# Rings of 16 row tiles and 8 results in an expert loop, and reordered steps of a WKV layer and a router

## The chip, the cores and the metric

The kernel runs on one core of one Trainium2 chip. A core has TensorE (PE in the profile), which does matmuls and transposes into PSUM; VectorE (DVE); ScalarE (ACT), which applies functions, each from a set of tables that has to be loaded; GpSimd (POOL); and SyncE (SP), which here only issues DMAs. The engines run their own instruction lists in order and wait for each other through semaphores. The metric is the device time of one execution in microseconds (us). The kernel before has a median of 520.93 us over 3 runs (518.31 to 520.94).

## The reference

Two blocks of a token mixer and a feed-forward layer, on x and a context of 8 sequences x 128 tokens x 256 features, float32:

```python
x = x + xattn0(ctx, ctx, layernorm(x))      # convolution along time, 16 heads of 8
x = x + ffn0(layernorm(x))                  # shared part + 16 experts of width 176, 6 chosen
x = x + wkv(k=layernorm(x), v=ctx)          # recurrence over the 128 tokens of a sequence
h = w_norm * rms_normalize(layernorm(x))    # second router works on this
x = x + layernorm(x) + routed(h) + sigmoid(h @ w_shared_gate) * shared(h)
# routed: logits = h @ w_router (32 experts), softmax, top 4 of 32 with their weights,
#   tokens sorted by expert, at most 128 rows for each expert,
#   y_e = (silu(h_e @ w_gate_e) * (h_e @ w_up_e)) @ w_down_e   (width 176), scaled, added back
# shared: the same gated form with width 704
```

## The kernel before

**Units.** The first feed-forward layer and the shared part of the second are cut into chunks of 128 hidden columns. The 8 sequences are two halves of 4 (512 tokens). A unit is one chunk for one half: units 0 to 24 are the first layer for half 0, 25 to 49 for half 1, 50 to 55 the shared part of the second layer for half 0, 56 to 61 for half 1. A unit is `gate_up(n)` on TensorE (24 matmuls of 512 columns, since each product is made of three, with operands split into a high and a low part), silu on ScalarE, for routed chunks a product with the token's weight on POOL (`weighted`), the product with the up half on VectorE (`hidden`), rounding to the high part on ScalarE (`round_hidden`), the low part on VectorE (`hidden_rest`), and `down(n)` on TensorE (12 matmuls of 256 columns). ScalarE also rounds each weight chunk (`round_chunk`), POOL loads low parts of weights back (`load_low`).

**Order by hand.** Each engine's list is a loop over units with `if n == ...` lines that put steps of the next layer between units, followed by a stretch (units 50 to 61) written out step by step. So half 0 goes through the WKV layer beside units 27 to 47, and half 1 through it beside units 50 to 55. The steps are: `differences(h)` on TensorE, `steps_out`, `gap_parts`, `powers`, `raised` and `reciprocal` on ScalarE, `gaps` (a scan), `excess`, `weights_sum`, `denominator`, `numerator`, `correction`, `quotient` on VectorE; then `tokens_out(h)` (transposes back, TensorE), `add_pairs`, `half_statistics`, `d_variance`, on ScalarE `d_deviation`, on VectorE `d_input`, `d_normal`; then `d_features(h)` (transposes), `d_features_out` on ScalarE, `d_features_rest` on VectorE, and `router(h)` (matmuls), `logits_out` on ScalarE, `largest` (row maximum, VectorE), `softmax_powers` (Exp, ScalarE), `choose` and `select` (softmax, top 4, VectorE). With both halves chosen, `queue_counts` counts tokens for each expert on TensorE, `positions` and `picks` follow on VectorE, `one_hot_act` and `one_hot_vec` build one-hot matrices, `tables(k)` on TensorE turns them into row lists, and `tables_out` frees the expert loop.

**Expert loop.** For each of 32 experts j: POOL gathers 128 rows by index into slot j % GR of XG (`gather`), TensorE transposes them (`rows_t`), ScalarE and VectorE split them (`round_rows`, `rows_rest`), TensorE multiplies with gate and up weights (`expert_gate_up`), ScalarE and VectorE make the hidden rows, TensorE transposes them and multiplies with the down weights (`expert_down`), ScalarE scales into slot j % RING of Y (`result_out`), and POOL scatters Y into DRAM rows (`scatter`). Gathers run ahead of scatters on POOL's list:

```python
for j in range(GAHEAD):
    gather(j)
for j in range(NT1):
    if j + GAHEAD < NT1:
        gather(j + GAHEAD)
    scatter(j)
```

`gather(j)` waits for the transpose of row tile j - GR; `result_out(j)` waits for the scatter of result j - RING. Each slot has its own semaphore. Weights come ahead by SP: gate and up weights in 8 pairs of experts, down weights in two groups of 4. After the loop SP loads the 4 planes of results (1 MB each, plane k holds each token's k-th chosen expert; plane 0 can be loaded once experts 0 to 28 are scattered, plane 1 after 29, plane 2 after 30, plane 3 after all), VectorE adds them for 6 sequences and POOL for 2, and SP stores.

**Memory.** XG, the one-hot matrices and Y share one area with the WKV layer's tensors.

The functions that the diff touches:

## Time and profile before

| | us |
|---|---|
| median of 3 runs | 520.93 |
| profiled execution | 523.96 |
| its span | 522.2 |
| TensorE busy | 430.1 |
| VectorE busy | 354.6 |
| ScalarE busy | 259.5 |
| POOL busy | 217.1 |

The mean clock granted to TensorE was 0.923 of full speed. How to read it: the span goes from the first to the last instruction; a share of busy time is an average over stages with different limits (the convolution up to about 70 us, units up to about 404, the expert loop up to about 496, the adds and the store to the end), so each stage has to be read by itself. A name such as PE PS L1545 is TensorE writing PSUM at line 1545 of the kernel (`gate_up`); L1564 is `down`, L1595 `differences`, L1606 `tokens_out`, L1613 `d_features`, L1625 `router`, L1633 `queue_counts`, L1644 `tables`, L1690 `expert_down`, L956 `result_out`, L768 `gather`, L774 `scatter`.

### The profile page before, as it was taken

What the parts mean: (1) busy time and instruction counts of PE and PEld (TensorE: products, weight loads), DVE (VectorE), ACT (ScalarE), POOL (GpSimd) and SP (SyncE); (2) the same over time, 40 slices, a digit from 0 to 9 for tenths busy, and PEclk for the clock granted to TensorE, in tenths of its full rate; (3) what the DMA queues carried; (4) which work ended last, traced back from release to release, by engine and by line L of the source; (5) the groups of instructions that cost most, each with busy time, mean ns of one, the idle gap of its engine ahead of it and who ended that gap; (6) DMA issues with size and microseconds to landing.
All of it is one profiled execution on the core that took longest, in us unless ns stands there. A gap on an engine that the chain in (4) does not pass through costs nothing.

```text
span 522.2 us, 7109 instructions
## 1 busy us (share of the span) xinstructions
PE 430.1 (82%) x2284; PEld 359.6 (69%) x2284; DVE 354.6 (68%) x613; ACT 259.5 (50%) x471; POOL 217.1 (42%) x211
## 2 busy tenths in 40 slices
PE   0799818999999999999999999396799889988800
PEld 0444308788888888888888888285698778877600
DVE  4799983647878764665977837898965756655244
ACT  1211024544555444589663746953563677776400
POOL 3399821024333341343544450003006477775343
PEclk9999965999999999999999999786899999998855
DMA  8880011199999997686979855139614488754282
GB/s 297 282 309 0 0 28 34 27 374 353 334 338 305 305 317 254 203 242 201 283 243 247 241 171 158 60 114 258 269 56 138 126 286 272 225 167 126 84 302 81
DMA packets 44397, 105.85 MB, mean 203 GB/s; under 512 B 6066, under 2 KB 13371, under 8 KB 43528
## 3 DMA queue, kind: packets, MB, share of 16 engines
q1 hardware_dynamic: 35096, 82.52, 48.5%
q0 software_dynamic: 8400, 22.67, 14.1%
q8 instruction: 19, 0.31, 0.2%
q10 hardware_dynamic: 864, 0.19, 0.2%
q14 instruction: 18, 0.15, 0.1%
HBM read 82.90 MB, written 22.74 MB: 202 GB/s over the span
## 4 chain that ended last, share of the span: by engine, by line
PE 50%; DVE 10%; DMA 9%; ACT 8%; issue 4%; POOL 2%; SPq 1%; DVEq 0%; ACTq 0%; POOLq 0%
PE PS L1545 24%; PE PS L1564 13%; DMA y_rows<-AREA,DST 6%; PE PS L1690 3%; PE PS L1668 3%; PE PS L1644 1%; DVE X L1508 1%; PE PS L1574 1%; POOL AREA L768 1%; DMA WRAW<-in_wall 1%; DMA ROWS<-y_rows 1%; PE PS L1625 1%; DMA MIX<-cw_rows 1%; DVE HLO L1099 1%; ACT HHI L848 1%
## 5 line engine op out<-in xcount | busy, mean ns | idle before, releaser
L1099 DVE TENSOR_TENSOR HLO<-HF,HHI 128x512 fp32r<-128x512 f32 x62 | 67.6, 1090 | 63.9 <-ACT HHI L848 61.8
L1545 PE MATMUL PS<-XHI,WHI 128*128 128x512 f32 x248 | 100.8, 406 | 10.1 <-ACT WHI L827 8.9
L757 POOL TENSOR_TENSOR MIX<-SGF,MIX 128x512 f32<-128x512 f32 x44 | 59.0, 1341 | 108.2 <-ACT SGF L842 66.7
L1545 PE MATMUL PS<-XLO,WHI 128*128 128x512 f32 x248 | 99.6, 402 | 0.0
L1545 PE MATMUL PS<-XHI,WLO 128*128 128x512 f32 x248 | 98.9, 399 | 0.0
L842 ACT ACTIVATE SGF<-PS 128x512 f32<-128x512 f32 x62 | 37.0, 597 | 98.0 <-PE PS L1545 97.9
L1564 PE MATMUL PS<-WHI,HHI 128*128 128x256 f32 x248 | 72.1, 291 | 4.9 <-DVE HLO L1099 4.9
L1564 PE MATMUL PS<-WHI,HLO 128*128 128x256 f32 x248 | 70.8, 285 | 0.0
L1564 PE MATMUL PS<-WLO,HHI 128*128 128x256 f32 x248 | 70.8, 285 | 0.0
L1545 PEld LDWEIGHTS PS<-XHI,WHI 128*128 128x128 f32 x248 | 48.4, 195 | 19.5 <-ACT WHI L827 9.1
L1545 PEld LDWEIGHTS PS<-XHI,WLO 128*128 128x128 f32 x248 | 48.1, 194 | 10.8
L1564 PEld LDWEIGHTS PS<-WHI,HHI 128*128 128x128 f32 x248 | 47.9, 193 | 9.4 <-DVE HLO L1099 7.4
L1545 PEld LDWEIGHTS PS<-XLO,WHI 128*128 128x128 f32 x248 | 48.4, 195 | 8.1
L768 POOL DMA_INDIRECT AREA<-xn_rows,SRC x32 | 34.9, 1091 | 43.6 <-DVEq L1349 32.4
L827 ACT ACTIVATE WHI<-WRAW 128x768 fp32r<-128x768 f32 x62 | 51.7, 836 | 1.4 <-DMA WRAW<-in_wall 1.4
L750 POOL DMA_DIRECT2D WLO<-low_parts x37 | 21.1, 570 | 69.0 <-PE PS L1564 67.9
L1564 PEld LDWEIGHTS PS<-WLO,HHI 128*128 128x128 f32 x248 | 48.1, 194 | 1.8
L1564 PEld LDWEIGHTS PS<-WHI,HLO 128*128 128x128 f32 x248 | 48.0, 194 | 0.0
L848 ACT ACTIVATE HHI<-HF 128x512 fp32r<-128x512 f32 x62 | 38.7, 625 | 14.5 <-DVE HF L1092 14.4
L774 POOL DMA_INDIRECT y_rows<-AREA,DST x32 | 34.3, 1072 | 23.7 <-ACT AREA L956 16.9
L1690 PE MATMUL PS<-MIX,AT 88*128 88x256 f32 x128 | 34.8, 395 | 10.1 <-ACT AT L928 10.1
L311 POOL TENSOR_TENSOR KV<-ROWS 128x1024 f32<-128x1024 f32 x16 | 30.8, 1942 | 16.6 <-PE PS L412 9.1
(210 smaller groups left out, 798.4 us busy)
## 6 DMA issues: line engine op xcount, KB each, us to landing
WRAW<-in_wall SPq DMA_DIRECT2D x62, 384.0 KB, 4.5
WLO<-low_parts POOLq DMA_DIRECT2D x37, 384.0 KB, 4.6
low_parts<-WLO SPq DMA_DIRECT2D x25, 384.0 KB, 4.5
MIX<-in_w SPq DMA_DIRECT2D x8, 704.0 KB
ROWS<-in_w SPq DMA_DIRECT2D x8, 704.0 KB, 7.5
y_rows<-ZR SPq DMA_DIRECT2D x16, 256.0 KB, 8.3
MIX<-cw_rows SPq DMA_DIRECT2D x16, 256.0 KB, 5.5
ROWS<-y_rows SPq DMA_DIRECT2D x3, 1024.0 KB, 5.6
```

The lines of the kernel that those rows point to most:

```text
L311: nc.gpsimd.tensor_tensor(KV[:, h % KVR, :, :, :], c.rearrange("p n (i o) -> p n i o", o=1).broadcast_to([P, KT * NB, HD, HD]), c.rearrang ...
L750: nc.gpsimd.dma_start(WLO[:, n % WLR, :], low_dram[source(n)]).then_inc(low_in[n % WLR], 16)
L757: nc.gpsimd.tensor_tensor(SGW[:, n % 2, :], SGF[:, n % 2, :], CWB[:, x % CWR, :], ALU.mult).then_inc(f_weighted, 1)
L768: nc.gpsimd.indirect_dma_start(XG[:, j % GR, :], None, xn_dram, bass.IndirectOffsetOnAxis(ap=SRC[:, j:j + 1], axis=0)).then_inc(gathered[j ...
L774: nc.gpsimd.indirect_dma_start(y_dram, bass.IndirectOffsetOnAxis(ap=DST[:, j:j + 1], axis=0), Y[:, j % RING, :], None, bounds_check=K1 * N ...
L827: nc.scalar.activation(WHI[:, n % WCH, :], WRAW[:, n % RAW, :], ACT.Copy).then_inc(w_rounded, 1)
L842: nc.scalar.activation(SGF[:, n % 2, :], PS[:, b_gate + n % 2, :], ACT.Silu).then_inc(f_silu, 1)
L848: nc.scalar.activation(HHI[:, n % 3, :], HF[:, n % 2, :], ACT.Copy).then_inc(f_hhi, 1)
L1099: nc.vector.tensor_tensor(HLO[:, n % 3, :], HF[:, n % 2, :], HHI[:, n % 3, :].bitcast(F32), ALU.subtract).then_inc(f_hlo, 1)
L1545: last = nc.tensor.matmul(PS[:, bank, :], low(w, n)[:, col:col + P], a[:, k, half(h), :].rearrange("p b t -> p (b t)"), start=(m == 0), st ...
L1564: last = nc.tensor.matmul(out_, a[:, n % 3, t * P:(t + 1) * P], low(w, n)[:, KT * 2 * P:], start=(c == 0 and t % 2 == 0 and m == 0), stop= ...
L1690: last = nc.tensor.matmul(PS[:, b_dn + j % 2, 0:C], AT[:, j % 2, k, :], W2_1[:, j % WR2, k, :], start=(k == 0), stop=(k == 1))
```

## The change

- GR from 8 to 16 (slots for gathered row tiles), GAHEAD from 10 to 16 (gathers issued before the first scatter), RING from 4 to 8 (result slots). Gathers and scatters share semaphores in pairs: gathers 2p and 2p + 1, scatters 2p - 1 and 2p; so `rows_t(j)` waits for both gathers of its pair and `result_out(j)` for the pair (j - RING + 1) // 2. XG now lies over the one-hot matrices of the tables.
- Three semaphores are dropped by counting on others (`p_summed`, `d_square`).
- Half 0: `tokens_out`, `add_pairs`, `half_statistics`, `d_deviation`, `d_input`, `d_normal`, `d_features` and its copies, and `router` one unit earlier on each engine; `largest` and `choose` on VectorE and `softmax_powers` on ScalarE after unit 48's steps; `select(0)` on VectorE between the rest of hidden 49 and `hidden(50)`.
- Half 1: `gap_parts(2)` ahead of `silu_step(53)`; `hidden_rest(53)` behind the quotients; `tokens_out(1)` ahead of `gate_up(55)`; `add_pairs(1)` to `d_normal(1)` right after `hidden(54)`; `d_features(1)` and `router(1)` ahead of `down(54)` and `down(55)`; Exp's table loaded ahead of `logits_out(1)`; `queue_counts` ahead of `gate_up(57)`; `add_shared(0)` behind `hidden_rest(56)`.

```diff
-GR = 8
-GAHEAD = 10
-RING = 4
+GR = 16
+GAHEAD = 16
+RING = 8
...
-        gathered = [sem(f"gathered{i}") for i in range(GR)]
-        scattered = [sem(f"scattered{i}") for i in range(RING)]
+        gathered = [sem(f"gathered{i}") for i in range(GR // 2)]
+        scattered = [sem(f"scattered{i}") for i in range(RING // 2)]
...
+        def wait_scattered(eng, p):
+
+            eng.wait_ge(scattered[p % (RING // 2)],
+                        32 * (p // (RING // 2) + 1) - 16 * (p % (RING // 2) == 0) - 16 * (p == NT1 // 2))
...
-                    for r in range(RING):
-                        sp.wait_ge(scattered[r], 16 * ((E1 - K1 + k + 1 + RING - 1 - r) // RING))
+                    for p in range((NT1 - K1) // 2 + 1 - RING // 2 if k == 0 else 0, (NT1 - K1 + k + 1) // 2 + 1):
+                        wait_scattered(sp, p)
                     sp.dma_start(back[k], yv[k]).then_inc(back_first if k < K1 - 2 else back_next, 16)
-                for r in range(RING):
-                    sp.wait_ge(scattered[r], 16 * ((NT1 + RING - 1 - r) // RING))
+                wait_scattered(sp, NT1 // 2)
...
                         XG[:, j % GR, :], None, xn_dram,
-                        bass.IndirectOffsetOnAxis(ap=SRC[:, j:j + 1], axis=0)).then_inc(gathered[j % GR], 16)
+                        bass.IndirectOffsetOnAxis(ap=SRC[:, j:j + 1], axis=0)).then_inc(gathered[j // 2 % (GR // 2)], 16)
 
                 def scatter(j):
                     gp.wait_ge(yout, j + 1)
                     nc.gpsimd.indirect_dma_start(
                         y_dram, bass.IndirectOffsetOnAxis(ap=DST[:, j:j + 1], axis=0),
                         Y[:, j % RING, :], None, bounds_check=K1 * NTOK - 1,
-                        oob_is_err=False).then_inc(scattered[j % RING], 16)
+                        oob_is_err=False).then_inc(scattered[(j + 1) // 2 % (RING // 2)], 16)
...
                     act.wait_ge(dn, j + 1)
-                    if j >= RING:
-                        act.wait_ge(scattered[j % RING], 16 * (j // RING))
+                    if j >= RING - 1:
+                        wait_scattered(act, (j - RING + 1) // 2)
                     nc.scalar.activation(Y[:, j % RING, :], PS[:, b_dn + j % 2, 0:C], ACT.Copy,
                                          scale=WS[:, j:j + 1]).then_inc(yout, 1)
 
@@ -1001,12 +1006,13 @@
                         nc.scalar.preload_act_table_set("natural_log_exp_and_others")
                         reciprocal(0)
                         reciprocal(1)
-                    if n == 45:
+                    if n == 44:
                         d_deviation(0)
-                    if n == 47:
+                    if n == 46:
                         d_features_out(0)
-                    if n == 49:
+                    if n == 48:
                         logits_out(0)
+                        softmax_powers(0)
                 for n in (50, 51):
                     silu_step(n)
                     round_hidden(n - 1)
@@ -1016,8 +1022,8 @@
                 round_hidden(51)
                 steps_out(2)
                 steps_out(3)
+                gap_parts(2)
                 silu_step(53)
-                gap_parts(2)
                 gap_parts(3)
                 nc.scalar.preload_act_table_set("natural_log_exp_and_others")
                 powers(2)
@@ -1029,18 +1035,18 @@
                 raised_power(3)
                 reciprocal(2)
                 round_chunk(54)
-                softmax_powers(0)
                 round_hidden(53)
                 reciprocal(3)
                 round_chunk(55)
                 silu_step(54)
+                round_chunk(56)
+                round_hidden(54)
+                d_deviation(1)
                 silu_step(55)
-                round_hidden(54)
+                round_chunk(57)
+                d_features_out(1)
                 round_hidden(55)
-                round_chunk(56)
-                round_chunk(57)
-                d_deviation(1)
-                d_features_out(1)
+                nc.scalar.preload_act_table_set("natural_log_exp_and_others")
                 logits_out(1)
                 softmax_powers(1)
                 silu_step(56)
@@ -1416,18 +1422,22 @@
                     if n == 41:
                         quotient(0)
                         quotient(1)
+                    if n == 42:
+                        add_pairs(0)
                     if n == 43:
-                        add_pairs(0)
-                    if n == 44:
                         half_statistics(0, c_added)
                         d_variance(0)
+                    if n == 44:
+                        d_input(0)
                     if n == 45:
-                        d_input(0)
+                        d_normal(0)
                     if n == 46:
-                        d_normal(0)
-                    if n == 47:
                         d_features_rest(0)
+                    if n == 48:
+                        largest(0)
+                        choose(0)
                 hidden_rest(NUB - 1)
+                select(0)
                 hidden(50)
                 add_units(1)
                 half_statistics(1, f_added)
@@ -1441,7 +1451,6 @@
                 hidden(52)
                 excess(2)
                 excess(3)
-                largest(0)
                 hidden(53)
                 weights_sum(2)
                 denominator(2)
@@ -1450,31 +1459,29 @@
                 denominator(3)
                 numerator(2)
                 numerator(3)
-                hidden_rest(53)
                 correction(2)
                 correction(3)
                 quotient(2)
                 quotient(3)
+                hidden_rest(53)
                 hidden(54)
-                hidden(55)
-                hidden_rest(54)
-                hidden_rest(55)
                 add_pairs(1)
                 half_statistics(1, c_added)
                 d_variance(1)
                 d_input(1)
                 d_normal(1)
-                choose(0)
+                hidden_rest(54)
+                hidden(55)
                 d_features_rest(1)
-                add_shared(0)
+                hidden_rest(55)
                 largest(1)
-                select(0)
                 choose(1)
                 select(1)
                 hidden(56)
                 positions()
                 picks(0)
                 hidden_rest(56)
+                add_shared(0)
                 picks(1)
                 one_hot_vec(1)
                 hidden(57)
@@ -1639,14 +1646,14 @@
                     if k % 2:
                         pe.wait_ge(d_onehot, k // 2 + 1)
                     else:
-                        pe.wait_ge(d_onehot_act, k // 2 + 1)
+                        pe.wait_ge(d_onehot_act, (NB + 1) * (k // 2 + 1))
                     for i in range(NB):
                         last = nc.tensor.matmul(tab, OHA[:, k % 2, i, :], OHB[:, k % 2, i, :],
                                                 start=(k == 0 and i == 0), stop=(k == K1 - 1 and i == NB - 1))
                     last.then_inc(d_table, 1)
 
                 def rows_t(j):
-                    pe.wait_ge(gathered[j % GR], 16 * (j // GR + 1))
+                    pe.wait_ge(gathered[j // 2 % (GR // 2)], 32 * (j // GR + 1))
                     if j >= 2:
                         pe.wait_ge(xgl, j - 1)
                     else:
@@ -1698,11 +1705,11 @@
                         factors_out()
                     if n == 28:
                         differences(0)
-                    if n == 43:
+                    if n == 42:
                         tokens_out(0)
+                    if n == 46:
+                        d_features(0)
                     if n == 47:
-                        d_features(0)
-                    if n == 48:
                         router(0)
                     if n == NCH:
                         down(NCH - 1)
@@ -1720,16 +1727,16 @@
                 down(51)
                 gate_up(54)
                 down(52)
+                tokens_out(1)
                 gate_up(55)
                 down(53)
-                tokens_out(1)
+                d_features(1)
+                router(1)
                 down(54)
                 down(55)
-                d_features(1)
-                router(1)
                 gate_up(56)
+                queue_counts()
                 gate_up(57)
-                queue_counts()
                 gate_up(58)
                 down(56)
                 tables(0)
```

## Rows read from the trace of the kernel before

**Rows 1.** Page, part 1: busy us, share of the span, instructions by engine.

```profile
PE 430.1 (82%) x2284; PEld 359.6 (69%) x2284; DVE 354.6 (68%) x613; ACT 259.5 (50%) x471; POOL 217.1 (42%) x211
```

**Rows 2.** Busy time by stretch: us, each engine's busy us, clock, DMA share, GB/s.

```profile
330.00:340.00 10.00, 3.06 (x7) 2.49 (x8) 9.11 (x12) 9.74 (x19) 0.00 (x0) 0.64 0.22 69
...
350.00:360.00 10.00, 4.55 (x31) 3.98 (x29) 9.34 (x34) 3.35 (x6) 3.83 (x6) 0.83 0.86 229
...
420.00:430.00 10.00, 7.69 (x47) 6.86 (x46) 5.32 (x11) 6.58 (x17) 7.87 (x8) 1.00 0.90 286
```

**Rows 3.** ScalarE's waits from 400 us on: total us, times, longest.

```profile
ACT AREA L956 <- DMA y_rows<-AREA,DST: 11.1, 5, 2.8
```

**Rows 4.** Timelines of VectorE and TensorE at 274 us: start, us, instruction.

```profile
273.93 1.67 DVE L1219 SCALAR_TENSOR_TENSOR AREA<-AREA 128x512 f32<-128x512 f32 x1
...
274.18 0.28 PE L1564 MATMUL PS<-WHI,HHI 128*128 128x256 f32 x1
```

**Rows 5.** Timelines of VectorE and TensorE, and selection and choice by stretch.

```profile
315.19 1.29 DVE L1150 TENSOR_TENSOR X<-PS,X 128x512 f32<-128x512 f32 x2 [1.19 <-PE PS L1564]
...
320.19 1.38 DVE L1170 TENSOR_SCALAR ROWS<-X,MV,RSTD 128x256 f32<-128x256 f32 x4
...
321.88 1.95 PE L1595 MATMUL PS<-DIFF,ROWS 128*128 128x128 f32 x16
...
363.50:366.30 2.80, 2.58 (x10) 0.50 1.05 366
...
366.30:368.35 2.05, 1.86 (x11) 0.85 1.03 423
```

**Rows 6.** VectorE's timeline, 341 to 350 us.

```profile
341.41 0.68 DVE L1099 TENSOR_TENSOR HLO<-HF,HHI 128x512 fp32r<-128x512 f32 x1
...
348.95 1.28 DVE L1226 TENSOR_TENSOR X<-PS,X 128x512 f32<-128x512 f32 x2
```

**Rows 7.** Timelines of three engines, chain of waits, busy time; 356 to 398 us.

```profile
356.14 1.50 PE L1613 MATMUL PS<-IDENT,ROWS 128*128 128x128 f32 x8 [4.05 <-DVEq L1251]
...
359.04 3.59 PE L1625 MATMUL PS<-GATE,ROWS 128*128 128x33 f32 x16 [1.40 <-ACT XHI L896]
...
370.27 0.70 PE L1633 MATMUL PS<-SEL,UPPER 128*128 128x256 f32 x2
...
360.53 1.65 DVE L1263 SCALAR_TENSOR_TENSOR X<-PS,SIG,X 128x256 f32<-128x256 f32 x4
...
363.03 1.28 ACT L905 ACT_TABLE_LOAD   x1
...
396.00 1.43 PE PS L1564 x12
...
397.43 2.75 PE PS L1545 x12
...
377.00:380.50 3.50, 3.40 (x15) 0.52 0.00 0
```

**Rows 8.** Timelines of POOL and ScalarE in the loop, chain of waits.

```profile
402.40 0.95 POOL L768 DMA_INDIRECT AREA<-xn_rows,SRC  x1 [0.30 <-issue]
...
414.50 1.53 POOL L768 DMA_INDIRECT AREA<-xn_rows,SRC  x1 [0.30 <-PE PS L1655]
...
471.97 0.97 POOL L768 DMA_INDIRECT AREA<-xn_rows,SRC  x1 [0.30 <-issue]
...
411.89 0.47 ACT L956 ACTIVATE AREA<-PS,WS 128x256 f32<-128x256 f32 x1
...
416.44 0.47 ACT L956 ACTIVATE AREA<-PS,WS 128x256 f32<-128x256 f32 x1
...
494.92 0.47 ACT L956 ACTIVATE AREA<-PS,WS 128x256 f32<-128x256 f32 x1 [1.22 <-PE PS L1690]
...
418.94 9.38 DMA y_rows<-AREA,DST
```

**Rows 9.** Chain of waits at the loop's end.

```profile
492.25 5.86 DMA y_rows<-AREA,DST
```

17 lines of the change are left out of this document (9 added, 8 removed).

## The prediction

> **What bounds the kernel now.** I read the page first, then the busy time by stretch, the waits, the timelines around the moved steps, and the chain of waits. The page shows TensorE busy 82% of the span [rows 1]. That average hides four stages. Up to about 318 us TensorE has no gap in steady units: whatever is put in front of it there costs its full length. From 320 to 380 us, where the second half of the tokens passes through the WKV layer and its routing, TensorE is busy only 3.06 and 4.55 us of 10 in the two stretches shown [rows 2]: there a chain through ScalarE and VectorE decides. From 404 to 496 us the expert loop runs. It has two limits. Undisturbed, one expert takes 2.27 us (results 0 and 2 start at 411.89 and 416.44). But POOL, which issues one gather and one scatter for each expert, needs more: the gathers that start at 414.50 and 471.97 are 20 pairs apart, 2.87 us each [rows 8]. With only 4 result buffers ScalarE must wait until a scatter 4 experts back has landed; those waits total 11.1 us in 5 places [rows 3]. After 496 us come the adds of the expert results and the store, which the change does not shorten.
>
> **The change part by part.** All sums are against the profiled execution's own 523.96 us (span 522.2); the median of the three runs shown is 520.93, 3.0 us less, and I take the differences over to it unchanged.
>
> *Transposes of the first half one unit earlier.* TensorE would start them at the end of gate/up 42, 274.18, where it now starts a down step. They need the second quotient, which ends at 273.93 + 1.67 = 275.60 [rows 4]. Nothing ahead of it on VectorE changes, so TensorE waits 1.4 us. No cover: the units that follow are gapless. The later steps of that half (statistics, deviation, normalizing, transposes, router) each move by one unit and keep their distance from one another. **+1.4 us** (0.4 to 1.6: 0.4 if the quotient took the 0.68 of a product of that shape elsewhere [rows 6]).
> The Trainium skill, page SBUF — State Buffer, section Who interferes with whom, says that a VectorE instruction with two SBUF inputs and a GpSimd instruction that reads SBUF exclude each other for the whole instruction. The trace agrees: this two-input operation took 1.67 us [rows 4], another of its shape 0.68 [rows 6]. By that rule the two-input operations of the choice below could be stretched the same way; by rows alone the term stays as given.
>
> *Choice of the first half beside units 48 and 49.* On ScalarE the two exponentials now sit between silu of 48 and of 49, and each change of function costs a table load of 1.28 us [rows 7]: one to Exp, one back. Silu 49 can start when the gate half of unit 49 is done; the two loads, the wait for the row maximum on VectorE and the two exponentials end about 0.7 us after it would have. VectorE runs the 11 operations of the choice (2.05 us [rows 5]) before it may take the rest of hidden 48. Down 48 waits for that rest. Today it is just in time (no gap). I take **+1.1 us** (0 to 2.6, both table loads).
>
> *Selection of the first half ahead of hidden 50.* Its 10 operations up to the ranks take 2.80 us [rows 5]. VectorE now waits 1.19 us before it adds units at 315.19; so that add comes 1.6 us late. Behind it hang statistics, deviation and the rows whose last one ends at 320.19 + 1.38 = 321.57; TensorE takes their differences at 321.88, 0.3 us later [rows 5]. So 1.3 us, less 0.1 where the delay of the term before hides a part: **+1.2 us** (0 to 1.9).
> So the second half starts its WKV part 3.7 us late.
>
> *Second half, WKV.* Gap parts 2 ahead of silu 53 fill 0.3 us in which ScalarE is idle; ScalarE is then busy without a break until it has rounded chunk 54, for which TensorE waits through most of 330 to 340 [rows 2]. −0.3. The rest of hidden 53 moves behind the quotients: −0.6 (its 0.68 less the overlap with the next [rows 6]). The transposes back now come right after the quotients instead of after gate/up 55 and down 53; VectorE's add of the pairs starts when rest 53 and hidden 54 are through, 346.2 instead of 348.95 [rows 6]. TensorE then has 1.2 us without work at 344, but it isn't late for anybody. From the add on the chain is the old one (statistics, deviation, normalizing, ending just before 356.14): it ends at 353.2, **−2.85 us**, and the transposes of the features start then instead of at 356.14, the router at 356.1 instead of 359.04 [rows 7].
>
> *From router to queue counts.* Old: router 3.59 us at half clock, then gate/up 56 and 57, queue counts at 370.27, because VectorE still had the choice and selection of the first half, the add of the shared part and those of the second half to do, and ScalarE loaded Exp's table (1.28) between logits and exponentials [rows 7]. New: these are gone from between or preloaded, so VectorE would be ready 5.3 us after the router (about 1.4 for logits, maximum and exponentials, 2.05 choice [rows 5], 1.9 of the selection's 2.80 up to the chosen set). TensorE, though, now runs down 54, down 55 and gate/up 56 first. At 2.4 GHz a down step is 1.43 us and a gate/up 2.75 [rows 7], the two downs some 2.95 together with the router's drain. If the clock is half for all of it but gate/up 56: 356.1 + 3.5 + 5.6 + 2.75 = 368.0, shift −2.3. If it has recovered by the router's end: 359.6 + 2.95 + 2.75 = 365.3, shift −5.0. If it never falls: −6.7. The clock was back 3.5 us after work resumed at 377.01 [rows 7], which is nearest to the middle case; I take **−4.7 us** for the whole second half (−2.3 to −6.7), the 2.85 above included. The shared add (four operations) now stands between rest 56 and the second picks; its cover is that the first table waits for ScalarE's one-hot, which hangs on the first picks, ahead of the add, and the second table comes a table's length later. If that cover fails, its 1.65 us [rows 7] come back (in the range). Tables, gathers and loop start all shift alike.
>
> *The loop.* 16 gathers go out before the first scatter, where 10 did and then POOL idled for free slots and for the first result. The eighth starts at 402.40 and takes 0.95 + 0.30 [rows 8]; at 1.27 each the seventeenth starts at 413.8, and scatter 0 at 415.1 (old basis). Scatter m then starts at 415.1 + 2.87 m up to m = 15; from there no gathers are left and a scatter takes 1.3. Result j wants to start at 411.89 + 2.27 j. With pairs of buffers on one semaphore an odd j needs scatter j − 7. Worst is j = 21: scatter 14 starts at 455.3, result 21 at 459.6, so ScalarE waits L − 4.3 us, L being the time to landing: 9.38 us in the longest case of the chain [rows 8], 5.86 at the end of the loop [rows 9]. I take 7.5, near their middle, for a stall of 3.2 (1.6 to 5.1 by the two). Result 31 then starts at 411.89 + 70.4 − 0.9 (without gathers and weights left to round, the last three steps are 0.3 us shorter each) + 3.2 = 484.6 against 494.92: **−10.3 us** (−5.8, with L = 12, to −11.9). What is late next is POOL and TensorE nearly together: POOL alone would reach scatter 31 at 415.1 + 15 × 2.87 + 16 × 1.33 = 479.4.
>
> *Tail.* The load of the second choice's rows now waits for scatter 30 too, since it shares a semaphore with 29. Scatter 29 took 5.86 us to land and the load started then [rows 9]; scatter 30 is issued one expert later, about 2 us, but then lands faster, as the 1 MB load that ran beside scatter 29 is through: **+0.5 us** (0 to 2).
>
> Sum: 1.4 + 1.1 + 1.2 − 4.7 − 10.3 + 0.5 = −10.8: 523.96 − 10.8 = 513.2 profiled, 520.93 − 10.8 = **510.1 us** as the median.
>
> **The rivals.**
> A, the front gives more than it gets: the late half stays at half clock (−2.3) and the shared add is uncovered (+1.65). Then 3.7 − 2.3 + 1.65 = +3.05 in front, −10.3 + 0.5 behind: −6.8, 514.2. For it: TensorE's 2.8 us of idle before the features, when 4.05 us before brought the clock down. Chance 0.23.
> B, the clock stays up: 3.7 − 6.7 − 10.3 + 0.5 = −12.8, 508.1. For it: in 420 to 430 TensorE had 2.3 us without work and the clock stayed at 1.00 [rows 2]. Chance 0.15. The Trainium skill, page TensorE: Matmul & The Clock Gate, Part 1, has the monitor run freely, not in step with the kernel; by that the same gap may fall either way from run to run. The trace has both cases (1.99 us of idle before 377.01, and the clock at 0.52 after it [rows 7]).
> C, scatters land later as traffic is denser (DMA share is already 0.90 early in the loop [rows 2]): L = 12, stall 7.7, loop −5.8; in all −6.3, 514.6. Against it: six more of the gathers go out where the share is lower. Chance 0.13.
> D, slower than before: a pair on POOL grows to p, as issuing beside more outstanding transfers costs POOL more, and the loop is POOL's. Scatter 31 then starts at 436.4 + 15 p; today about 496.2. With the rest at −0.5 it decides from p = 4.0 on; at p = 4.6 it is +9.2 in the loop and 529.6 in all. Its nearest row is the 1.53 of one gather [rows 8], which with 0.30 twice over would be 3.7. Against it: 20 pairs at 2.87. Chance 0.04.
> E, the deeper rings change nothing, as another wait (weights of either layer) takes the place: loop −1, in all −1.5, 519.4. Against it: between the ring stalls the loop runs at 2.27 with every load on time. Chance 0.05.
> The forecast: 0.40.
>
> **How the numbers follow.** Less than 0.5% (2.6 us) a measurement of this kernel can't tell from no change. Faster are forecast, A, B and C, 0.91, of which 0.01 is kept back: 0.90. Within: E and the edges, 0.06. Slower: 0.04. The range goes from 505.5 (B, with the loop's far end and the smaller early terms) to 516.0 (A or C, with each a part of the other); D, E and the far ends left out are some 2 in 10.
>
> **What would show it.** Right: a TensorE gap of about 1.4 us ahead of the first transposes; differences some 3.7 us later than 321.88; the second half's normalized rows at about 353.2 + 3.7; queue counts near 369; ScalarE's waits for scatters down from 11.1 to about 3 us; POOL without a break from the first gather to scatter 15; the clock near 1.00 through the loop; result 31 some 11 us earlier than 494.92. Wrong: pairs on POOL well over 2.9 us, ScalarE waiting over 5 us for scatters, or experts that wait for weights.

## The result and the profile after

The changed kernel has a median of **514.86 us** over 9 runs (512.36 to 517.12), the kernel before one of 520.93 over 9 (518.16 to 529.39); the ratio is 0.9867, 95% interval 0.9835 to 0.9898. So it is faster, by 6 to 7 us where 10.8 were forecast; 514.86 lies in the range and is closer to the rivals A (514.2) and C (514.6) than to the forecast of 510.1. The profiled execution took 512.71 us, its span is 510.5.

Page, part 1, of the changed kernel: busy us of each engine, share of the span and instructions. It answers to [rows 1].

```profile
PE 423.7 (83%) x2284; PEld 355.3 (70%) x2284; DVE 353.5 (69%) x613; ACT 262.8 (51%) x474; POOL 220.5 (43%) x211
```

The instructions of TensorE are as many as before; it is 6.4 us less busy at a mean granted clock of 0.927 against 0.923. To see where the time went I measured every stage from the end of gate/up 42, the last point that the change doesn't touch. It is reached at 274.34 us before and at 271.71 after, so 2.6 us of the profiled difference of 11.7 us of span belong to the unchanged part. (The end is that of the last matmul's row. Where down 42 follows at once it starts 0.16 us before that end, at 274.18; the prediction and the expectations count the old order from there, so their figures for it are 0.15 higher than those below.)

| us, from the end of gate/up 42 | before | before, 2nd trace | after | after, 2nd trace |
|---|---|---|---|---|
| differences of half 1 | 47.54 | 47.55 | 51.28 | 51.28 |
| feature transposes of half 1 | 81.80 | 81.33 | 82.86 | 82.87 |
| queue counts | 95.93 | 95.93 | 97.93 | 97.47 |
| first row transposes of the loop | 129.54 | 129.26 | 130.94 | 130.45 |
| from there to result 31 | 91.04 | 91.24 | 79.90 | 80.35 |
| from result 31 to the end | 27.28 | 27.94 | 27.95 | 28.07 |

The second traces are of two runs described below; that of before is of one of its slow executions (526.36 us), so its stages are compared and not its total.

Timeline of TensorE in the changed kernel: start, us, line, operation, out<-in, count, and in brackets the idle time before it and what ended it. These answer to [rows 4, 5, 7].

```profile
273.00 1.09 PE L1613 MATMUL PS<-IDENT,AREA 128*128 128x128 f32 x8 [1.29 <-DVE AREA L1225]
...
308.53 0.39 PE L1571 MATMUL PS<-WHI,HHI 128*128 128x256 f32 x1 [1.04 <-DVE HLO L1105]
...
322.99 2.05 PE L1602 MATMUL PS<-DIFF,ROWS 128*128 128x128 f32 x16 [0.47 <-DVEq L1179]
...
354.57 1.97 PE L1620 MATMUL PS<-IDENT,ROWS 128*128 128x128 f32 x8 [2.97 <-DVEq L1257]
...
357.94 3.60 PE L1632 MATMUL PS<-GATE,ROWS 128*128 128x33 f32 x16 [1.39 <-ACT XHI L901]
...
369.64 0.59 PE L1640 MATMUL PS<-SEL,UPPER 128*128 128x256 f32 x2
...
377.58 0.36 PE L1571 MATMUL PS<-WHI,HHI 128*128 128x256 f32 x1 [1.42 <-DVE X L1269]
```

The 1.29 is the wait for the second quotient, the 1.04 down 48's wait for the rest of hidden 48. The differences start at 322.99; 51.28 − 47.54 = 3.74 us later than before, counted from the same point. The late half starts its features at 354.57 after 2.97 us of idle, and the router after 1.39 more.

Chain of waits of the changed kernel in the same stretch (start, us, what), then the busy time by stretch (us, busy us of each engine, clock, DMA share, GB/s):

```profile
357.94 3.60 PE PS L1632 x16
361.53 5.28 PE PS L1571 x24
366.81 2.99 PE PS L1552 x12
...
375.78 1.66 DVE X L1269 x4
```

```profile
354.00:366.00 12.00, 10.03 (x46) 9.66 (x47) 7.10 (x24) 5.83 (x10) 4.34 (x6) 0.50 0.81 230
...
362.00:366.00 4.00, 4.00 (x21) 4.00 (x21) 3.25 (x17) 1.69 (x3) 0.53 (x1) 0.50 0.79 241
...
420.00:430.00 10.00, 10.00 (x64) 9.38 (x63) 7.45 (x14) 8.65 (x23) 8.17 (x7) 1.00 0.98 291
```

The chain runs through TensorE without a break from the router to the queue counts, and TensorE runs at 1.2 GHz: downs 54 and 55 are the 24 matmuls of 5.28 us, where two down steps at full clock would be 2.86 [rows 7]. In the loop the clock stays at 1.00 until its last result, and TensorE has no gap in 420 to 430, where it had 2.3 us [rows 2]. The loop of before did not stay at full clock; its last 20 us by stretch, in the same columns:

```profile
470.00:480.00 10.00, 9.71 (x53) 8.82 (x51) 5.74 (x10) 6.03 (x15) 6.46 (x7) 0.86 0.53 153
480.00:490.00 10.00, 8.38 (x41) 7.67 (x42) 3.98 (x8) 6.16 (x16) 2.95 (x3) 0.83 0.14 49
```

ScalarE's timeline in the loop, its waits for scatters, and the chain of waits there; they answer to [rows 3] and [rows 8]:

```profile
447.30 0.47 ACT L961 ACTIVATE AREA<-PS,WS 128x256 f32<-128x256 f32 x1 [1.96 <-DMA y_rows<-AREA,DST]
...
456.38 0.47 ACT L961 ACTIVATE AREA<-PS,WS 128x256 f32<-128x256 f32 x1 [0.16 <-DMA y_rows<-AREA,DST]
```

```profile
ACT AREA L961 <- DMA y_rows<-AREA,DST: 2.1, 2, 2.0
```

```profile
438.21 9.00 DMA y_rows<-AREA,DST
```

11.1 us of waits in 5 places have become 2.1 in 2. The large one that is left is result 15, which waits for the pair of scatters 7 and 8; scatter 8 starts at 438.21 and lands 9.00 us later. The Trainium skill, page DMA: Bandwidth & Descriptors, section Why a DMA increments its semaphore by 16 and not by 1, says that a wait meant for the first of two DMAs in flight on one semaphore can pass before its data has landed, since early completions of the second fill the count. The changed kernel therefore waits for the count of both, and the trace shows what that asks of it: slot 7 belongs to scatter 7 alone, which started at 435.61, and result 15 started only when scatter 8 had landed too.

POOL's timeline in the loop of the changed kernel (last gather before the first scatter, scatter 0, scatters 15 and 16):

```profile
413.11 0.95 POOL L773 DMA_INDIRECT AREA<-xn_rows,SRC  x1 [0.30 <-PE PS L1662]
414.36 1.03 POOL L779 DMA_INDIRECT y_rows<-AREA,DST  x1 [0.30 <-issue]
...
458.29 1.02 POOL L779 DMA_INDIRECT y_rows<-AREA,DST  x1 [0.30 <-issue]
459.62 1.00 POOL L779 DMA_INDIRECT y_rows<-AREA,DST  x1 [0.30 <-issue]
```

17 gathers go out before scatter 0, the 16 ahead and the loop's first. From scatter 0 to scatter 15 POOL issues without a break: (458.29 − 414.36) / 15 = 2.93 us a pair, where 2.87 were taken.

### The profile page after: what moved, and what is told of

It is laid out like the page before. It is cut to its first block, busy times and chain, and to the rows that moved or that the text cites. A ratio compares the mean times of both kernels' runs of the same rounds, so it can differ in the third digit from the quotient of the medians.

```text
span 510.5 us, 7118 instructions
## 1 busy us (share of the span) xinstructions
PE 423.7 (83%) x2284; PEld 355.3 (70%) x2284; DVE 353.5 (69%) x613; ACT 262.8 (51%) x474; POOL 220.5 (43%) x211
## 4 chain that ended last, share of the span: by engine, by line
PE 51%; DVE 15%; ACT 7%; DMA 6%; issue 5%; SPq 1%; DVEq 0%; POOL 0%; ACTq 0%; POOLq 0%
PE PS L1552 21%; PE PS L1571 13%; PE PS L1675 5%; PE PS L1697 5%; DMA y_rows<-AREA,DST 2%; DVE HLO L1105 2%; DVE X L1515 1%; PE PS L1651 1%; DMA WRAW<-in_wall 1%; DVE HF L1098 1%; DMA MIX<-cw_rows 1%; DMA ROWS<-y_rows 1%; PE PS L1632 1%; PE PS L1581 1%; ACT HHI L853 1%
## 5 line engine op out<-in xcount | busy, mean ns | idle before, releaser
L1571 PEld LDWEIGHTS PS<-WHI,HHI 128*128 128x128 f32 x248 | 48.5, 195 | 10.7 <-DVE HLO L1105 6.8
L779 POOL DMA_INDIRECT y_rows<-AREA,DST x32 | 36.9, 1153 | 11.9 <-issue 8.2
L1697 PE MATMUL PS<-MIX,AT 88*128 88x256 f32 x128 | 33.2, 381 | 2.9 <-ACT AT L933 2.7
```

The lines of the kernel that those rows point to most:

```text
L779: nc.gpsimd.indirect_dma_start(y_dram, bass.IndirectOffsetOnAxis(ap=DST[:, j:j + 1], axis=0), Y[:, j % RING, :], None, bounds_check=K1 * N ...
L1571: last = nc.tensor.matmul(out_, a[:, n % 3, t * P:(t + 1) * P], low(w, n)[:, KT * 2 * P:], start=(c == 0 and t % 2 == 0 and m == 0), stop= ...
L1697: last = nc.tensor.matmul(PS[:, b_dn + j % 2, 0:C], AT[:, j % 2, k, :], W2_1[:, j % WR2, k, :], start=(k == 0), stop=(k == 1))
```

## The experiments

Twelve runs followed: ten other kernels, and the two of the comparison once more. "Front" is the time from the end of gate/up 42 to the first row transposes of the loop (129.54 before, 130.94 changed), "loop" that from there to result 31 (91.04 and 79.90).

**The rings alone.** The kernel before with the new sizes, shared semaphores and area, and the order of the steps as it was.

```diff
-GR = 8
-GAHEAD = 10
-RING = 4
+GR = 16
+GAHEAD = 16
+RING = 8
```

> The rings, shared semaphores and area layout of the changed kernel, with every step in the old order. Theory 1 (the loop brings all of the gain and the reordering costs something): 9 to 11 us from rows_t(0) to the last result, 7 to 9 faster than before in the median, so some 513, and faster than the changed kernel by 1 to 2. Rival (the reordering brings part of the gain, the loop less than the traces show): 3 to 5 us faster, 516 to 518, slower than the changed kernel.

Measured: 516.93 us over 6 runs (513.83 to 521.15), ratio 0.988 (0.984 to 0.9919), which can't be told from that of the whole change, where 1 to 2 us faster had been expected. Loop 82.44, front 134.49. The front is 5 us longer than before although nothing in it was changed; TensorE's timeline of the rings alone shows where, the row of the kernel before stands behind it:

```profile
376.51 0.39 PE L1569 MATMUL PS<-WHI,HHI 128*128 128x256 f32 x1 [1.99 <-DVE HLO L1104]
...
379.43 7.09 PE L1649 MATMUL PS<-AREA 128*128 128x64 f32 x32 [0.32 <-ACT AREA L920]
```

```profile
379.92 4.08 PE L1644 MATMUL PS<-AREA 128*128 128x64 f32 x32
```

In both kernels TensorE had the same 1.99 us without work ahead of down 56, and in both the clock fell. In the rings alone it stayed at 0.50 up to 388 us, while before it was at 0.93 already in 380 to 384. The table takes 3.0 us more for it, and gate/up 58 behind it 5.01 instead of 3.01. That execution, 521.15, was the longest of its 6, so the loop's gain is the loop's figure and not the whole profiled difference.

**The order alone.** The changed kernel with 8 row tiles, 10 gathers ahead, 4 results and a semaphore for each slot.

```diff
-GR = 16
-GAHEAD = 16
-RING = 8
+GR = 8
+GAHEAD = 10
+RING = 4
```

> The new order of steps with the old rings (8 row tiles, 10 ahead, 4 results, one semaphore each). Theory 1: the loop starts 1 to 1.5 us later than in the kernel before, counted from unit 42, and the time is 1 to 2 us slower than before, 522. Rival: 1 to 3 us faster.

Measured: 522.89 us over 12 runs (517.63 to 526.32), ratio 0.9998 (0.9961 to 1.0035). Differences at 51.28, front 129.71, loop 90.84 with waits for scatters of 10.9 us. The reordering costs 3.7 us early, gives them back late, and is worth nothing in sum: what gain can be measured is the rings'.

**The late half's part alone.** The changed kernel with the first half's steps back at their old units: transposes after gate/up 43, choice and selection after the rest of hidden 55.

```diff
-                    if n == 42:
+                    if n == 43:
                         tokens_out(0)
...
-                    if n == 48:
-                        largest(0)
-                        choose(0)
                 hidden_rest(NUB - 1)
-                select(0)
...
                 hidden_rest(55)
+                choose(0)
+                select(0)
```

> The changed kernel with the first half's steps put back (transposes after unit 43, choice and selection not beside units 48 to 50: largest between excess and hidden 53, the exponentials after round_chunk(54), choose and select of half 0 after hidden_rest(55)). By the terms of the prediction (1.4 + 1.1 + 1.2) the second half starts its WKV part 3.7 us earlier than in the changed kernel; 4.9 us of selection and choice go back, 2.8 of them into a wait of VectorE for the router. Theory 1: 1.5 to 3 us faster than the changed kernel, about 512. Rival (the choice costs as much where it stood): no difference.

Measured: 514.1 us over 6 runs (509.75 to 516.8), ratio 0.9839 (0.9791 to 0.9886). Differences at 47.55, features at 79.02, front 126.78, loop 81.91. The three early terms are gone and nothing is paid for it later: the front is 4.2 us shorter than the changed kernel's. (By the times alone, 0.9839 against 0.9867, the two can't be told apart.) Its timeline of TensorE, router and queue counts:

```profile
354.79 3.60 PE L1631 MATMUL PS<-GATE,ROWS 128*128 128x33 f32 x16 [1.39 <-ACT XHI L901]
...
365.75 0.70 PE L1639 MATMUL PS<-SEL,UPPER 128*128 128x256 f32 x2 [0.47 <-DVEq L1306]
```

VectorE, with the choice and the selection of the first half still to do while the router runs, is only 0.47 us late for TensorE. So bringing the choice of the first half forward cleared a place that had room.

**TensorE kept at work through its gaps.** The changed kernel with matmuls into a free bank ahead of the features and the router.

```diff
+                def fill(count):
+                    pe.wait_ge(f_silu, 55)
+                    for _ in range(count):
+                        nc.tensor.matmul(PS[:, b_gate, 0:P], IDENT[:, :], ONES[:, :], start=True, stop=True)
...
                 down(53)
+                fill(24)
                 d_features(1)
+                fill(14)
                 router(1)
```

> The changed kernel with 24 extra matmuls of 128 columns on TensorE ahead of the second half's feature transposes and 14 ahead of its router, into a PSUM bank nobody reads. They fill gaps of 2.97 and 1.39 us. If the half clock is what undid the late gain, the router takes 1.9 instead of 3.6 us and down 54 and 55 3.0 instead of 5.3, queue counts come 4 us earlier and the time falls by 2.5 to 4 us, to 511 or 512. If the chain through VectorE decides there instead, the clock stays up and the time changes by less than 1 us.

Measured: 515.06 us over 6 runs (512.46 to 519.68), ratio 0.9872 (0.9824 to 0.992); front 129.77. Timeline of TensorE (each added matmul stands as two in the counts):

```profile
352.85 5.52 PE L1704 MATMUL PS<-ONES,IDENT 128*128 128x128 f32 x48
358.21 1.04 PE L1620 MATMUL PS<-IDENT,ROWS 128*128 128x128 f32 x8
359.08 3.29 PE L1704 MATMUL PS<-ONES,IDENT 128*128 128x128 f32 x28
362.21 1.87 PE L1632 MATMUL PS<-GATE,ROWS 128*128 128x33 f32 x16
```

Two matters in one: the router takes 1.87 us instead of 3.60, and the added matmuls (5.52 and 3.29 us) are longer than the gaps of 2.97 and 1.39, so the features start 2.2 us later. The queue counts come at 96.49, 1.0 to 1.4 us earlier than in the changed kernel and not the expected 4, and the front is 0.7 to 1.2 us shorter. The median, 515.06, shows nothing of it.

**The same, sized to the gaps.**

```diff
-                fill(24)
+                fill(12)
                 d_features(1)
-                fill(14)
+                fill(6)
```

> The changed kernel with half of the extra matmuls: 12 ahead of the feature transposes and 6 ahead of the router. At 0.22 us each, as measured in the run with 24 and 14 (5.36 and 3.13 us), they take 2.7 and 1.3 us and fit gaps of 2.97 and 1.39. The transposes then start where they do in the changed kernel (82.9 us after the end of gate/up 42), the router takes 1.9 us, and queue counts come 3 to 4 us earlier than without (94 to 94.5 against 97.9 and 96.7). Time 3 us below the changed kernel. Rival: the clock falls anyway, as before, and nothing changes.

Measured: 513.25 us over 6 runs (511.27 to 514.76), ratio 0.9837 (0.979 to 0.9883). Front 127.78, which is 3.2 less than the changed kernel's 130.94 and 2.7 less than its second trace's 130.45. Timeline of TensorE:

```profile
354.17 2.84 PE L1704 MATMUL PS<-ONES,IDENT 128*128 128x128 f32 x24
357.31 1.09 PE L1620 MATMUL PS<-IDENT,ROWS 128*128 128x128 f32 x8 [0.30 <-DVEq L1257]
358.24 1.50 PE L1704 MATMUL PS<-ONES,IDENT 128*128 128x128 f32 x12
360.21 1.94 PE L1632 MATMUL PS<-GATE,ROWS 128*128 128x33 f32 x16 [0.47 <-ACT XHI L901]
...
369.20 0.59 PE L1640 MATMUL PS<-SEL,UPPER 128*128 128x256 f32 x2
```

The features start as early as without the fill (82.87 us after gate/up 42), so the 3 us are the clock's. With work in the gap TensorE stays at 2.4 GHz through transposes and router. Behind them it fell all the same: in 364 to 366 the clock was 0.50, and downs 54 and 55 together took until the next gate/up 4.4 us, where they took 3.0 in the kernel with the longer fills. So this gives back most of the missing part of the late half's gain, but not all. The median is 1.6 us below the changed kernel's 514.86, where 3 were expected, and the intervals overlap: the gain is shown by the stage, not by the time.

**Eight results alone.** The rings alone, but with 8 row tiles and 10 gathers ahead.

```diff
-GR = 16
-GAHEAD = 16
+GR = 8
+GAHEAD = 10
 RING = 8
```

> The old order with only the result ring at 8; gathered tiles stay at 8 with 10 ahead. POOL then issues its 22 last gathers between scatters at some 2.87 us a pair, from the first scatter on. Theory A (POOL's total work sets the loop): scatter 0 at the old place, 21 pairs after it, results held to 2.87 us an expert only once 8 results of lead are used up (0.6 us lost to POOL per expert, so near j = 12 with 7.5 us to landing), end of the loop some 5 us earlier than before: about 86 us from the first row transposes to result 31, where it was 91.0 and is 82.4 with both rings. Theory B (only the waits for scatter slots matter): 82 to 83, like both rings.

Measured: 518.92 us over 10 runs (516.15 to 525.58), ratio 0.9927 (0.9892 to 0.9962). Loop 87.35. ScalarE waits for no scatter at all. TensorE waits once for gathered rows (that gather was issued at 424.35 and landed 9.44 us later) and once, for 3.33 us, for something that the profile doesn't name; timeline of TensorE:

```profile
433.83 0.44 PE L1659 MATMUL PS<-IDENT,AREA 128*128 128x128 f32 x2 [1.31 <-DMA AREA<-xn_rows,SRC]
...
451.09 2.04 PE L1694 MATMUL PS<-MIX,AT 88*128 88x256 f32 x4 [3.33 <-issue]
```

A load of down weights was issued at 446.4, so it may have been that; the clock was 0.67 in 450 to 460 behind it. So 87.35 shows that eight results remove all waits for scatters, but isn't a clean figure of what 10 gathers ahead cost.

**Sixteen gathers ahead alone.** The rings alone, but with 4 results, each with its own semaphore.

```diff
-RING = 8
+RING = 4
```

> The old order with 16 row tiles, 16 gathered ahead and the 4 result slots of before. Theory A and B alike expect little: scatters start no earlier, so each result waits for the scatter 4 before it; in the first 16 experts POOL is in pairs (2.87 us), after that scatters alone (1.33 us) keep up and the loop runs at 2.27. About 88 us from the first row transposes to result 31. If gathers alone were the trouble, 82.

Measured: 518.83 us over 10 runs (516.47 to 527.29), ratio 0.9952 (0.9909 to 0.9996). Loop 88.68. ScalarE's timeline:

```profile
424.63 0.47 ACT L957 ACTIVATE AREA<-PS,WS 128x256 f32<-128x256 f32 x1 [3.98 <-DMA y_rows<-AREA,DST]
...
449.94 0.47 ACT L957 ACTIVATE AREA<-PS,WS 128x256 f32<-128x256 f32 x1 [1.95 <-DMA y_rows<-AREA,DST]
...
459.14 0.47 ACT L957 ACTIVATE AREA<-PS,WS 128x256 f32<-128x256 f32 x1 [2.56 <-DMA y_rows<-AREA,DST]
```

With the gathers first the first scatter is late, so a short ring of results stalls at once (3.98 us). Alone, the results give 3.7 us of the loop (with the unnamed wait in it) and the gathers 2.4; together 8.4 to 11.1. That sixteen gathers without the results give little is shown; how much of the 8.4 to 11.1 the eight results would give without the unnamed wait stays open.

**Steps placed by what the runs had shown.** The late half's part alone, with the choice of the first half beside unit 49 and the selection after the rest of hidden 55, and the shared add ahead of hidden 56.

```diff
                     if n == 49:
                         logits_out(0)
+                        softmax_powers(0)
...
+                    if n == 49:
+                        largest(0)
+                        choose(0)
...
                 select(1)
+                add_shared(0)
                 hidden(56)
```

> The rings and the second half's new order, but half 0's transposes back at their old place, its exponentials after unit 49's silu and its choice after hidden 49 (both engines have 3.7 us or more of wait there), its selection after the rest of hidden 55 (a wait of 2.8 us for the router) and the add of the shared part ahead of hidden 56 (a wait of 2.1 us). Differences of the second half 47.7 us after the end of gate/up 42 as in the kernel before (51.3 in the changed one), down 56 without a wait for the add, first row transposes at 125 to 126 (130.9 and 129.7 in the changed order, 126.9 with only the first half put back). Time 4 to 5 us below the changed kernel, 510. Rival: the steps cost the same anywhere, 514 to 515.

Measured: 511.37 us over 6 runs (508.08 to 515.44), ratio 0.9803 (0.9736 to 0.9869). Differences at 47.66, features at 79.13, front 126.40, loop 81.78. The choice beside unit 49 costs 0.1 us and not 1.1. Moving the shared add is worth 0.4 to 0.5 us (a front of 126.40 against 126.78 without either move).

**The changed kernel a second time**, beside the next two on the same chip. No edit.

> The changed kernel once more, beside the next two on one chip. Between the two traces of its order so far (changed, and the order with the old rings) queue counts lay 97.9 and 96.7 us after the end of gate/up 42. Theory (the front's cost is fixed up to the first stretch at half clock, and the rest depends on when the clock returns): differences at 51.3, transposes at 82.9, router at 86.2 again to 0.1 us; first row transposes anywhere from 129.7 to 131; loop 80 to 83; median 514 to 515. Rival (the change alone decides): all of them to 0.1 us.

Measured: 516.08 us over 6 runs (514.67 to 517.51), ratio 0.9881 (0.9829 to 0.9933); front 130.45, loop 80.35. The stages repeat to 0.5 us; the early 51.28 repeats to the hundredth. The router starts at 85.77 and not at 86.23: here the clock still was at full speed for the feature transposes (1.09 us instead of 1.97) and fell behind them.

**Both: steps placed so, and gaps filled.**

```diff
                 down(53)
+                fill(11)
                 d_features(1)
+                fill(6)
                 router(1)
```

> The kernel with the steps moved into waits, and 11 and 6 extra matmuls of 128 columns in TensorE's two gaps of the second half. If both savings stand alone, the first row transposes come 2 to 3 us earlier than its 126.6, at 124, and the time is 2 us below its 511.4, 509. Rival (with the clock up, VectorE's choice and the tables are next): under 1 us.

Measured: 511.01 us over 6 runs (510.34 to 516.5), ratio 0.9795 (0.9733 to 0.9857). Queue counts at 91.00 instead of 93.02, but the front is 125.85 instead of 126.40: of 2.0 us won by the clock 1.5 are lost again on the way to the loop. Timeline of TensorE:

```profile
365.83 0.70 PE L1640 MATMUL PS<-SEL,UPPER 128*128 128x256 f32 x2 [1.31 <-DVEq L1306]
...
374.10 0.39 PE L1571 MATMUL PS<-WHI,HHI 128*128 128x256 f32 x1 [1.66 <-DVE HLO L1105]
...
377.01 3.79 PE L1651 MATMUL PS<-AREA 128*128 128x64 f32 x32 [1.21 <-ACT AREA L920]
```

TensorE waits for VectorE's selection, for the rest of a hidden chunk and for ScalarE's one-hot, 4.2 us in all: the stretch has become VectorE's and ScalarE's, and a faster TensorE isn't worth anything more there.

**Scatter ahead of the gather on POOL.** The kernel of the last run, with the two lines of the loop exchanged.

```diff
                 for j in range(NT1):
+                    scatter(j)
                     if j + GAHEAD < NT1:
                         gather(j + GAHEAD)
-                    scatter(j)
```

> The kernel of the run before, with each scatter ahead of the gather that stood before it on POOL's list. Every scatter up to 15 then starts 1.3 us earlier, with POOL's sum of work unchanged. ScalarE's waits for scatters are 3.4 to 4.5 us in two places in three traces: by theory they shrink to 1 to 2 and the loop from 81.8 to 79.5 us or so, the time by 1.5 to 2. Rival (landing times make the wait, and denser traffic takes it back): no change.

Measured: **510.02 us** over 6 runs (507.16 to 513.23), ratio 0.9751 (0.9691 to 0.9812), the best of all; beside it, on the same chip, the changed kernel took 516.08. Its interval lies wholly below that kernel's (0.9829 to 0.9933). Loop 80.09 instead of 82.53, front the same (125.84). Waits of ScalarE for scatters, first with the scatter first, then with the gather first:

```profile
ACT AREA L961 <- DMA y_rows<-AREA,DST: 2.8, 2, 2.1
```

```profile
ACT AREA L961 <- DMA y_rows<-AREA,DST: 3.6, 2, 2.4
```

The waits account for 0.8 of the 2.4 us of the loop. The busy time by stretch shows the rest, first with the scatter first, then with the gather first:

```profile
450.00:460.00 10.00, 8.19 (x50) 7.13 (x48) 5.65 (x10) 6.53 (x18) 7.86 (x8) 1.00 0.66 189
```

```profile
450.00:460.00 10.00, 8.30 (x41) 7.59 (x42) 4.80 (x9) 6.82 (x18) 7.83 (x8) 0.83 0.46 134
```

With the gather first TensorE's clock fell in 450 to 460; a mean of 0.83 over 10 us is worth about 1.7 us, and 0.8 + 1.7 is the 2.4. The same sum fits every loop with both rings. Where the clock stayed at 1.00 (both traces of the changed kernel, the late half's part alone, the gaps filled to size, the steps placed, and this one), the loop less its waits for scatters is 77.3 to 77.8 us, with waits of 2.1 to 4.5. In the three others (82.44, 82.53 and 82.69) the clock's mean was 0.83 in 450 to 460. So the exchange is worth some 0.8 us of waits here, less than the expected 2, and the clock's 1.7 us came or stayed away without it. The two medians differ by 1.0, inside their spread.

**The kernel before a second time.** No edit.

> The kernel before, once more, against itself. Its trace in this study lies 3 us above its median and the changed kernel's 2 us below; the stages changed add up to 9 us in the traces and the medians to 6 or 7. Theory (what differs lies in the unchanged part up to unit 42, where the traces so far spread over 271.7 to 274.8): the loop takes 90.8 to 91.2 again, first row transposes 129.5 to 129.8 after the end of gate/up 42, and the rest is in the start. Rival (the first trace's loop was slow): loop 88 to 90.

Measured: 522.42 us over 10 runs (518.11 to 527.58), ratio 0.996 (0.9915 to 1.0006). Front 129.26, loop 91.24, tail 27.94. The stages of the first trace were typical, so the smaller median difference doesn't come from an odd trace of before.

## Why the prediction was right or wrong

*The wait for the quotient, +1.4.* Right: the transposes start 1.45 us after the point at which the next work could have started (271.55, counted as the prediction counts it), of which the profile shows 1.29 as idle.

*Choice beside units 48 and 49, +1.1.* Right: a gap of 1.04 ahead of down 48. By moving the same steps one unit on it falls to 0.1.

*Selection ahead of hidden 50, and the sum of 3.7.* Right: 3.74 in every kernel that has these three edits (51.28 five times, against 47.54 before), so 1.3 for the selection.

*Second half, WKV, −2.85.* Right in the main, at the upper end: from the differences to the features 34.26 us before, 31.58 after (−2.7), and 34.26 against 31.47 without the first half's part (−2.8). The second trace of before has 33.78, and against that it is −2.2.

*From router to queue counts, the step that failed.* The forecast took −4.7 for the whole late half, the case in which the clock has recovered by the router's end. Measured, the late half gives 130.94 − 129.54 − 3.74 = −2.3 us, −2.8 in the second trace (130.45) and −3.6 in the order alone (129.71). At the queue counts it is −1.7 and −2.2; the rest comes behind them. The mechanism of each bound was right and the wrong one was chosen: the router took 3.60, the two downs 5.28 and gate/up 56 2.99, which is the first case of that paragraph (half clock for all but gate/up 56, −2.3). I argued from how soon the clock came back after 377.01, a gap of 1.99 us with steady work behind it; here TensorE had 2.97 us of idle, a short burst, and 1.39 more [rows 7 has 4.05 and 1.40 at that place]. The proof is the kernel with fills sized to the gaps: gaps of 0.30 and 0.47, router 1.94, and the late half gives 127.78 − 129.54 − 3.74 = −5.5. That lies between the middle case and rival B's −6.7, since the clock fell behind the router even there.

*The shared add.* Rival A had it uncovered at +1.65. The row is there (1.42 ahead of down 56, ended by L1269), but it is no loss against before, where TensorE waited 1.99 at the same place for a rest of a hidden chunk. From queue counts to the loop it is 33.01 us after and 33.61 before (33.33 in the second trace). One wait took the place of another, as the add moved ahead of hidden 56 confirms (0.4 to 0.5 us). So of rival A's two mechanisms the clock is shown, and the add, though uncovered, adds nothing against before.

*The loop, −10.3.* Right in size: −11.1 and −10.7 in the two traces of the changed kernel; over the eight traces with both rings and the gather first it is 79.90 to 82.69, mean 81.6, −9.5. Only 9.0 of the 11.1 are waits for scatters. The other 2.1 I put down to the clock, which in the loop of before had means of 0.86 and 0.83 in 470 to 490 and after stayed at 1.00. The forecast took 2.27 us an expert from a stretch at full clock and so had that part in its sum without naming it, and rival B's argument, the clock of 1.00 in 420 to 430, overlooked those 20 us. The place of the stall was wrong. It was put at result 21, for scatter 14 with 7.5 us to landing; it came at result 15, for scatter 8 with 9.00, and was 1.96 and not 3.2. POOL's pair of 2.93 and the 17 gathers ahead of scatter 0 came as forecast. Rival C, later landings that cost 7.7, is refuted (2.1 to 4.5 us of waits), D (pairs of 4.0 or more) and E (another wait takes over) too.

*The tail, +0.5.* 27.28 to 27.95, but the second trace of before has 27.94. Not shown.

*The sum.* By the stages the changed kernel gains 9.1 us (+1.40, −11.14, +0.67) and in the second trace 9.0, 1.7 less than the 10.8: the failed step gave 2.4 less, the loop 0.8 more. The medians give less still: 6.1, or 3.5 to 8.9 by the ratios and their intervals. One reason is in the way I carried the differences over: the profiled execution of before lay 3.0 us above its median, that of after 2.15 below, and 2.6 us of that are the unchanged part up to unit 42 (271.7 to 275.3 over the traces). The second trace of the changed kernel is of an execution at its median (516.01 and 516.08), both of before are of executions above theirs (523.96 and 526.36 against 520.93 and 522.42). So some 1 to 3 us of the 9 that the stages show are probably not in a typical run of before, and in which stage they lie stays open: there is no trace of an execution of before at its median. That 514.86 lies so near rival A's 514.2 is chance: A had +3.05 in front where 1.40 came, and the medians differ by less than the stages.

## What to carry to other kernels

When a step is pulled forward in front of a full engine, it costs its length there at once, and what it clears later is worth only the room that was missing there: here 3.7 us were paid, and with the old place of the steps only 0.5 us had been short. An idle gap of TensorE costs its length and can cost the half clock of what follows; if the gap can't go, work of about its length in it gave most of that back here, and more than its length took it away again. Of two rings that feed the same issuing engine the row tiles alone gave little while the results were short, so look for which ring holds the loop before deepening the other. And take a loop's waits and its clock apart before you price an edit by one trace: here one fall of the clock was worth twice what the exchange of two issues saved in waits.

## What the runs showed of the hardware

After the same 1.99 us without work ahead of down 56, TensorE needed 4.08 us (before), 3.79 (its second trace) and 7.09 (rings alone) for the 32 matmuls of the first table, a stretch that none of them changes. With down 56 ahead of it and gate/up 58 behind it the rows add up to 9.9, 8.5 and 14.7 us. Behind gaps of 1.04 and 1.42 in the changed kernel and of 1.66 in the kernel with steps placed and gaps filled the clock stayed at 1.00. In the loops with both rings the length of the gap doesn't decide it either: with the steps placed, the gaps filled and the gather first the clock fell to 0.55 in 452 to 454, behind 1.91 us in which TensorE was idle, and in the late half's part alone it stayed at 1.00 behind 2.28 us at the same place. And with the gaps filled to size it fell at about 363.0 us, when since 354.17 TensorE had been idle for 0.30 and 0.47 us only. The Trainium skill, page TensorE: Matmul & The Clock Gate, Part 1, has the activity monitor run freely, not in step with the kernel. By that the same gap can cost differently from run to run. The three traces with 1.99 us agree with it, at nothing (second trace of before), 1.4 (before) and 6.2 us (rings alone) of longer matmuls, and with it a single trace can't price a gap of this size.

The same happened ahead of all edits: the first router's 32 matmuls took 7.01 us in the trace of before and 5.20 in that of after, behind the same 1.55 us of idle.

Indirect scatters of 128 rows took up to 9.00 us from issue to landing in the changed loop, no longer than the 9.38 of before [rows 8], although the share of the DMA engines in 420 to 430 rose from 0.90 to 0.98; with 8 slots nearly all of it is hidden.

The second quotient's last operation on VectorE took 1.67 us before [rows 4] and 1.65 after, and the same operation one step earlier 0.69 in both; in both traces a product of POOL on 128x512 (1.35 and 1.32 us) had started 0.2 us ahead of the long one. So the stretched operation that the prediction took as it stood came again, beside the same work of POOL.
